# A vision transformer layer on one core: patch embedding in 6 steps of 128 rows instead of 8 of 112, and image loads apart from each other

### What is the reference?

```python
# patches: (B, 196, 768), a patch is 3 channels x 16 rows x 16 columns
h = einsum('bnd,de->bne', patches, W1) + b1          # 768 -> 192
h = gelu(layernorm(h) * ln_w + ln_b)
h = einsum('bnd,de->bne', h, W2) + b2
h = concatenate([cls_tok, h], axis=1)                # 197 tokens
h = h + causal_attention(layernorm(h))               # 12 heads of 16
h = h + attention_with_routed_lora(layernorm(h))     # 8 experts, top 2, rank 16
```

### Which lines change?

The six steps use 128 rows each: rows 0 to 63 are loaded, the third channel a second time shifted by 8 columns, and three VectorE copies fill rows 64 to 127. The bias comes by a bf16 matmul of its own, with the bias cut into three bf16 parts at the start. An image has four loads, and each of the eight of a pair stands at a place of its own in GpSimd's order. Most fills move from VectorE to GpSimd. The orders of all engines are new. The diff, cut to its core:

```diff
-        w1_s = sb("w1_s", [SHIFT + XR, QH, D])
+        w1_s = sb("w1_s", [128, STEPS, D])
+        b1_s = sb("b1_s", [65, D], BF16)
+        ones_b = sb("ones_b", [65, HALF], BF16)
-        xb = sb("xb", [SHIFT + XR, 2, GRID, IMG])
+        xb = sb("xb", [128, 2, GRID, IMG])
...
-                pool.dma_start(xb[PATCH * c:PATCH * (c + 1), b, :, :], img[c]).then_inc(x_in[b].sem, 16)
+                skip = QH if c == CHANNELS else 0
+                pool.dma_start(xb[PATCH * c:PATCH * (c + 1), b, :, 0:IMG - skip],
+                               img[min(c, 2), :, :, skip:IMG]).then_inc(x_in[b].sem, 16)
...
-                for q in range(QH):
-                    mm = pe.matmul(ps[0:HALF, 6 + b, a * D:(a + 1) * D],
-                                   xb[:, b, 7 * a:7 * a + 7, q:q + PATCH * (GRID - 1) + 1:PATCH],
-                                   w1_s[:, q, :], start=(q == 0), stop=(q == QH - 1))
+                dst = ps[0:HALF, 6 + b, a * D:(a + 1) * D]
+                pe.matmul(dst, ones_b[:, :], b1_s[:, :], start=True, stop=False)
+                for q in range(STEPS):
+                    mm = pe.matmul(dst, xb[:, b, 7 * a:7 * a + 7, q:q + PATCH * (GRID - 1) + 1:PATCH],
+                                   w1_s[:, q, :], start=False, stop=(q == STEPS - 1))
...
-                dst = xb[SHIFT:SHIFT + XR, b, :, :].rearrange("p g (j q) -> p g j q", q=PATCH)[:, :, :, 0:QH]
-                src = xb[0:XR, b, :, :].rearrange("p g (j q) -> p g j q", q=PATCH)[:, :, :, QH:PATCH]
-                dve.tensor_copy(dst, src).then_inc(x_copied[b].sem, 1)
+                px = xb[:, b, :, :].rearrange("p g (j q) -> p g j q", q=PATCH)
+                dve.tensor_copy(px[64:96, :, :, 0:6], px[0:32, :, :, 6:12])
+                dve.tensor_copy(px[96:128, :, :, 0:4], px[0:32, :, :, 12:16])
+                dve.tensor_copy(px[96:128, :, :, 4:6], px[32:64, :, :, 6:8]).then_inc(x_copied[b].sem, 1)
```

GpSimd's loads, after (the head of its body, and the places of the others):

```diff
-                    load_x(i3, 0, 0)
-                    load_x(i3, 0, 1)
-                    load_x(i3, 0, 2)
-                if live(i2):
-                    rsqrt(0, i2, 0)
-                if live(i1):
-                    zero(i1, 0, 0)
-                    zero(i1, 0, 1)
-                if live(i3):
-                    load_x(i3, 1, 0)
-                    load_x(i3, 1, 1)
-                    load_x(i3, 1, 2)
+                    cut_lo(1, i0, 2)
+                    zero(i1, 0, 0)
+                    zero(i1, 0, 1)
+                    zero(i1, 1, 0)
+                    zero(i1, 1, 1)
+                    rsqrt(0, i2, 0)
+                    zero(i1, 2, 0)
+                    zero(i1, 2, 1)
+                    load_x(i3, 0, 0)
+                    zero(i1, 3, 0)
+                    load_x(i3, 0, 1)
+                    load_x(i3, 1, 0)
+                    rsqrt(0, i2, 1)
...
                     rsqrt(1, i2, 1)
+                    load_x(i3, 1, 1)
                     keep(1, i0)
+                    load_x(i3, 0, 2)
...
                     keep(0, i2)
+                    load_x(i3, 0, 3)
                     rsqrt(2, i1, 1)
+                    load_x(i3, 1, 2)
...
                     cut_lo(1, i1, 1)
+                    load_x(i3, 1, 3)
                     cut_mid(1, i1, 2)
-                    cut_lo(1, i1, 2)
```

Of the other orders the prediction speaks of the row maxima of the first layer on TensorE (`turn_max`) and of VectorE's copy of image 0:

```diff
                     qk2_start(i1, 2, ((rest_done[1], i1, 1),))
+                    turn_max(0, i2, 0, ((hwT_copied, i1, 2),))
                     pass1(0, i2, 7, 1, ((max_done[0], i2, 6),))
+                    pass1(0, i2, 8, 0, ((max_done[0], i2, 7),))
                     qk2(i1, 2)
-                    pass1(0, i2, 8, 0, ((max_done[0], i2, 7),))
-                    turn_max(0, i2, 0, ((hwT_copied, i1, 2),))
                     pass1(0, i2, 9, 1, ((max_done[0], i2, 8),))
...
                     norm(2, i1, 1)
+                    copy_x(i3, 0)
                     choose1(i1)
```

More of the change, by code:

```diff
@@ L45 @@
 XR = CHANNELS * PATCH
-SHIFT = 64
+STEPS = 6
 EXPERTS, RANK = 8, 16
@@ L182, in vit_tower @@
         weights_in = cnt("weights_in", 0)
-        bias_row = cnt("bias_row", 0)
+        b1_in = cnt("b1_in", 0)
+        b1_cut = cnt("b1_cut", 0)
+        ones_set = cnt("ones_set", 0)
         init_done = cnt("init_done", 0)
         wait_held = cnt("wait_held", 0)
-        x_in = [cnt(f"x_in{b}", CHANNELS * 16) for b in range(2)]
+        x_in = [cnt(f"x_in{b}", (CHANNELS + 1) * 16) for b in range(2)]
         x_copied = [cnt(f"x_copied{b}", 1) for b in range(2)]
@@ L477, in body @@
                 if live(i1):
-                    zero(i1, 1, 1)
-                    zero(i1, 2, 0)
-                    zero(i1, 2, 1)
+                    zero(i1, 3, 1)
+                    zero(i1, 4, 0)
                 if live(i2):
@@ L517, in body @@
                     cut_lo(1, i1, 1)
+                if live(i3):
+                    load_x(i3, 1, 3)
+                if live(i1):
                     cut_mid(1, i1, 2)
-                    cut_lo(1, i1, 2)
             for i in range(-3, LOOP_FROM):
                 body(i)
+                if i == -3:
+                    fills = [(gT[:, :, :], 0.0), (V[0][:, :, :, :], 0.0), (V[1][:, :, :, :], 0.0),
+                             (mx[:, :, :, :], 0.0), (comb[:, :, :], 1.0), (O[0][:, :, :], 1.0), (O[1][:, :, :], 1.0),
+                             (lg[:, :, :], 0.0), (Ks[0][SR:SR + PARTS, :, :], 1.0), (Ks[1][SR:SR + PARTS, :, :], 1.0),
+                             (nT2[:, :, :], 1.0), (P[:, :, :], 0.0),
+                             (V[0][:, :, :, HD:HD + 1], 1.0), (V[1][:, :, :, HD:HD + 1], 1.0),
+                             (packed[0][:, :, :], 1.0), (packed[1][:, :, :], 1.0)]
+                    assert len(fills) == N_INIT
+                    for k, (dst, value) in enumerate(fills):
+                        pool.memset(dst, value).then_inc(init_done.sem, 1)
+                        pool.wait_ge(init_done.sem, k + 1)
             with pool.Fori(LOOP_FROM, LOOP_TO) as i:
@@ L754, in body @@
                 i2 = i + 2
-                i3 = i + 3
                 if live(i2):
-                    patch(i2, 0, 1)
+                    patch(i2, 0, 0, ((rest_done[1], i0, 3), (rest_done[0], i1, 3),))
                 if live(i_1):
@@ L764, in body @@
                 if live(i2):
-                    patch(i2, 1, 0, ((rest_done[1], i0, 2), (v_copied[0], i1, 2),))
-                    turn_h0(i2, 0)
+                    patch(i2, 0, 1)
                 if live(i1):
                     pass2(0, i1, 1, 0, 0, ((exp_done[0], i1, 1),))
+                    pass2(0, i1, 1, 1, 1, ((exp_done[0], i1, 2),))
+                    av(0, i1, 0, ((av_copied[1], i_1, 5), (hwT_copied, i0, 2),))
+                if live(i2):
+                    patch(i2, 1, 0, ((rest_done[1], i0, 2), (v_copied[0], i1, 2),))
+                if live(i1):
+                    pass2(0, i1, 2, 0, 0, ((exp_done[0], i1, 3),))
+                    pass2(0, i1, 2, 1, 1, ((exp_done[0], i1, 4),))
+                    av(0, i1, 1, ((mT_copied[0], i1, 2),))
+                    pass2(0, i1, 3, 0, 0, ((exp_done[0], i1, 5),))
+                if live(i2):
+                    turn_h0(i2, 0)
+                if live(i0):
+                    pass1(1, i0, 0, 1, ((exp_done[0], i1, 6), (exp_done[1], i_1, 10),))
                 if live(i2):
@@ L771, in body @@
                 if live(i1):
-                    pass2(0, i1, 1, 1, 1, ((exp_done[0], i1, 2),))
+                    pass2(0, i1, 3, 1, 0, ((exp_done[0], i1, 7),))
+                if live(i0):
+                    pass1(1, i0, 1, 1, ((max_done[1], i0, 1),))
                 if live(i2):
@@ L775, in body @@
                 if live(i1):
-                    av(0, i1, 0, ((av_copied[1], i_1, 5), (hwT_copied, i0, 2),))
-                    pass2(0, i1, 2, 0, 0, ((exp_done[0], i1, 3),))
-                    pass2(0, i1, 2, 1, 1, ((exp_done[0], i1, 4),))
+                    av(0, i1, 2, ((av_copied[0], i1, 1),))
+                    pass2(0, i1, 4, 0, 0, ((exp_done[0], i1, 8),))
+                    av(0, i1, 3, ((av_copied[0], i1, 2),))
+                    pass2(0, i1, 4, 1, 1, ((max_done[1], i0, 2), (exp_done[0], i1, 6),))
+                    pass2(0, i1, 5, 0, 0, ((exp_done[0], i1, 9),))
+                if live(i2):
+                    turn_h0(i2, 1)
+                if live(i1):
+                    pass2(0, i1, 5, 1, 1, ((exp_done[0], i1, 10),))
                 if live(i0):
-                    v2(i0, 0, ((h1_copied, i2, 1), (rest_done[1], i0, 3),))
-                    pass1(1, i0, 0, 0, ((exp_done[0], i1, 5), (exp_done[1], i_1, 11),))
+                    pass1(1, i0, 2, 0, ((exp_done[0], i1, 11), (exp_done[1], i_1, 12),))
                 if live(i1):
[L783 to L794, removed]
                     av(0, i1, 4, ((av_copied[0], i1, 3),))
                 if live(i0):
[L797 to L802, removed]
+                    pass1(1, i0, 3, 1, ((exp_done[0], i1, 12), (max_done[1], i0, 2),))
                 if live(i1):
@@ L806, in body @@
```

(114 more changed lines are left out.)

175 lines of the change are left out of this document (79 added, 96 removed).

### Where does the old version spend its time?

One profiled execution on the slowest core, in us unless ns is written; L12 is line 12 of the kernel. 1 busy time (PEld: TensorE's weight loads), 2 busy tenths in 40 slices (PEclk: granted clock), 3 DMA queues, 4 the chain that ended last, 5 costly groups with the idle time before them and its releaser, 6 DMA issues. The chain is left out here.

```text
span 4979.0 us, 127158 instructions
## 1 busy us (share of the span) xinstructions
PE 4620.7 (93%) x41344; PEld 3756.8 (75%) x41344; DVE 3096.4 (62%) x7253; ACT 2408.9 (48%) x4414; POOL 1868.4 (38%) x2948
## 2 busy tenths in 40 slices
PE   5899999999999999999999999999999999999996
PEld 4677777777777777777777777777777777777774
DVE  4556666666666666666656656656666666666653
ACT  1444544544544544554554555445445455455452
POOL 2333443443433433433433433433333434333331
PEclk8899999999999999999999999999999999999997
DMA  3344444444544544544544544554444444444431
GB/s 65 67 87 89 86 86 88 88 85 87 89 84 86 89 85 86 88 87 84 89 87 85 89 87 84 89 88 80 88 90 81 88 89 84 87 89 86 86 80 41
DMA packets 504371, 419.97 MB, mean 84 GB/s; under 512 B 115646, under 2 KB 485445, under 8 KB 504318
## 3 DMA queue, kind: packets, MB, share of 16 engines
q1 hardware_dynamic: 468798, 337.86, 32.7%
q0 software_dynamic: 24576, 77.09, 12.7%
q10 hardware_dynamic: 10944, 4.33, 0.5%
HBM read 118.61 MB, written 21.80 MB: 28 GB/s over the span
## 5 line engine op out<-in xcount | busy, mean ns | idle before, releaser
L1185 DVE TENSOR_REDUCE mx<-ps 98x4 f32<-98x788 f32 (+2 forms) x1536 | 1288.1, 870 | 579.9 <-PE ps L695 575.8
L990 ACT ACTIVATE P<-ps 99x788 f32<-99x788 f32 (+2 forms) x1536 | 1082.2, 742 | 218.9 <-PE ps L722 195.2
L541 PE MATMUL ps<-w_s,xb 112*98 112x192 f32 x4096 | 774.2, 343 | 34.1 <-DVE xb L1268 33.7
L722 PE MATMUL ps<-Qs,Ks 99*99 99x197 bf16 (+2 forms) x6144 | 665.8, 245 | 134.9 <-DMA Qs<-mT 97.7
L695 PE MATMUL ps<-Ks,Qs 96*98 96x197 bf16 (+2 forms) x6144 | 738.2, 243 | 54.1 <-DVE mx L1185 30.8
L722 PEld LDWEIGHTS ps<-Qs,Ks 99*99 99x99 bf16 (+1 forms) x6144 | 534.5, 127 | 329.5 <-issue 205.9
L413 POOL CAST parts<-rest 128x396 bf16<-128x396 f32 x384 | 197.7, 515 | 1544.4 <-DVE rest L1178 1544.4
L541 PEld LDWEIGHTS ps<-w_s,xb 112*98 112x98 f32 x4096 | 721.7, 258 | 59.5 <-issue 53.3
L695 PEld LDWEIGHTS ps<-Ks,Qs 96*99 96x99 bf16 (+1 forms) x6144 | 550.9, 126 | 132.6 <-DVE mx L1185 80.5
L743 PE MATMUL ps<-P,V 128*32 128x197 f32 x12288 | 614.9, 318 | 37.6 <-POOL P L450 33.9
L980 ACT ACTIVATE O<-ps 128x197 f32<-128x197 f32 x768 | 258.2, 336 | 636.1 <-PE ps L743 626.6
(11 more groups left out here) (99 smaller groups left out, 6539.7 us busy)
## 6 DMA issues: line engine op xcount, KB each, us to landing
Qs<-parts SPq DMA_DIRECT2D x768, 99.0 KB, 3.3
Ks<-parts SPq DMA_DIRECT2D x768, 99.0 KB, 3.5
xb<-in_x POOLq DMA_DIRECT2D x384, 196.0 KB, 7.3
Qs<-parts SPq DMA_DIRECT2D x768, 49.5 KB, 2.7
Ks<-parts SPq DMA_DIRECT2D x768, 49.5 KB, 2.3
packed<-O SPq DMA_DIRECT2D x512, 74.2 KB, 2.7
spread<-inv_dram SPq DMA_DIRECT2D x512, 74.2 KB, 2.3
out<-outb SPq DMA_DIRECT2D x256, 73.5 KB
```

The lines of the kernel that those rows point to most:

```text
L541: mm = pe.matmul(ps[0:HALF, 6 + b, a * D:(a + 1) * D], xb[:, b, 7 * a:7 * a + 7, q:q + PATCH * (GRID - 1) + 1:PATCH], w1_s[:, q, :], start ...
L722: mm = pe.matmul(ps[0:r, 2 * z + h // 2, c0 + lo:c0 + TOK], Ks[s][0:SR + PARTS, hd, tile_cols(2 * b + a)], Qs[s][0:SR + PARTS, hd, image_c ...
L990: nc.scalar.activation(dst, score_slot(z, ROWS[a], lo, TOK - lo), ACT.Exp, scale=SCALE).then_inc(exp_done[s].sem, 1)
L1185: dve.tensor_reduce(mx[0:ROWS[a], b, a, GH * g:GH * (g + 1)].rearrange("p (k h) -> p k h", k=2), score_slot(z, ROWS[a], 0, keys), AX_X, AL ...
```

### What were the times without the change?

| | before |
|---|---|
| time, median of 3 runs | 4968.14 us (4965.29 to 4977.56) |
| the profiled execution: time, span | 4980.65 us, 4979.0 us |
| busy TensorE, its weight loads | 4620.7 us (93%), 3756.8 us (75%) |
| busy VectorE, ScalarE, GpSimd | 3096.4 (62%), 2408.9 (48%), 1868.4 us (38%) |
| TensorE busy from 2000 to 3000 us | 945.0 us |
| granted TensorE clock, 1000 to 4800 us | 0.99 of full speed |

### What was expected?

The prediction took TensorE, busy 93% of the span, to bound the kernel: 4968 us less 150 for shorter patch blocks less 20 for waits gives about 4798 us, range 4710 to 4880.

### Faster or slower?

The edit saved 6.3% of the run time.

The kernel after takes 4657.51 us (median of 4 runs, 4650.24 to 4660.02), the kernel before 4966.91 us (4965.29 to 4977.56). The ratio is 0.9365, 95% interval 0.9354 to 0.9376: 309 us less, twice the 150 us that the shorter patch blocks were to save.

What follows compares the result with a forecast made beforehand.

Steps and rivals of the forecast that it cites:

- The work of the patch blocks: On TensorE, six steps for eight and a bias matmul: about 0.6 us less a block, 150 us (140 to 160) over 256 blocks.
- That this work would shorten the time nearly one for one: TensorE, busy 93% of the span, bounds the kernel, so work taken off it should shorten the time almost equally.
- the term for the waits: TensorE's waits, 97.7 us for row maxima and 33.9 us for masking: the new orders gain 20 us net.
- That the loads and copies lie off the path: Longer copies add some 65 us on VectorE (62% busy), more loads 72 us on GpSimd (38% busy), both off the path.
- the way to a slower time that the forecast named: Loads or copies hold VectorE or GpSimd: 64 pairs wait 3 us more, losing 190 us, about 5010 us; slower has chance 0.06.

### Why was the prediction right in its direction and too small by half?

**The main cause.** Of the 309 us, the new orders of the engines give 209 us and the new patch layout 103 us on top of them: with the new orders and the old layout put back the kernel took 4760.4 us, beside 4969.8 before and 4657.5 after. Most of the orders' gain is waiting that ended: TensorE was idle for 320 us before, and for 185 us with the new orders and the old layout. Its largest single piece is the wait for the DMA that brings the row maxima of the scores, 97.7 us before and under 2 us with the new orders. The rest is 67 us by which the other matmuls follow each other faster, and 13 us less before the first matmul (all three from the profiled executions).

**The work of the patch blocks** was forecast as 150 us (140 to 160) less on TensorE, the bias matmul at 0.09 us. Right: 739.7 us became 582.0, 158 us less, and the bias matmul takes 0.08 us.

**That this work would shorten the time nearly one for one** was wrong, in both ways. With the old orders the new layout alone made the kernel slower, 5154.6 us for 4969.8. With the new orders it gave 103 of 158 us, since about 35 us of idle time and 14 us on the other matmuls came in its place. The likely reason is that TensorE's work also hides the chains of the other engines: as it went, TensorE's idle time rose from 320 to 462 us in the old orders and from 185 to 220 us in the new. In the old orders, 0.6 us less in each block and a fourth load in front of the maxima made a wait of at most 1.9 us into one of up to 3.8 us in each pair, 181.9 us in all; these runs do not part the shorter blocks from the fourth load. With the loads one by one at other places that wait was under 3 us, or fell mostly on the second layer's maxima (56.8 us in all), and the new layout was still slower than before, 5071.0 and 5048.5 us. So that the change came out faster at all is owed to the orders and not to the saving that the forecast built on; as far as the forecast goes, the direction was luck in part.

**The step that failed** is the term for the waits, the 20 us that the new orders were to give back beside the 150. It was far too small: the orders alone were worth 209 us, and in the change as a whole TensorE's idle time fell by 101 us, the same other matmuls took 53 us less and the two ends of the span 10 us less. The reason behind it does not hold either. The forecast put the wait for the row maxima down to too little work between the turning of the maxima and their reader, and took only some of its 97.7 us as gain. The trace of before had it otherwise: the maxima's DMA of 13.9 KB was issued behind three image loads of 196 KB, and its first packet started after theirs had ended, together with the last ones of three 99 KB DMAs of SyncE that the loads had slowed: 7.5 us to landing where 1.8 us are enough. With the loads moved elsewhere and the old orders kept, the DMA landed after 2.1 to 2.2 us in three kernels, and TensorE waited for it under 3 us in all in each of them. No run moved the turning of the maxima alone.

The clock is a smaller part of the miss. In the run of the layout alone, products behind a wait of 2.99 us started 0.64 us apart that otherwise start 0.33 us apart, that is at 1.2 in place of 2.4 GHz, and a wait there cost more than its length. In the change itself the half-clock stretches went from 231 to 202 us, and of the 53 us on the other matmuls some 23 are the clock's. That is an estimate: those that start in half-clock stretches took 170.2 us before and 124.3 us after, and half of the difference is counted. The other 30 us are closer succession at full clock, and no run shows their cause. The Trainium skill (TensorE: Matmul & The Clock Gate, section "Why this matters for your kernels") warns that gaps between bursts of matmuls bring the clock down; the trace of the layout alone agrees, with a half-clock stretch at 59 of 62 such waits.

**That the loads and copies lie off the path** is shown in part for the changed kernel, and does not hold in general. The copies came out at 1.68 us an image for the forecast's 1.5, a load at the forecast's 0.56 us. TensorE waits for no image data there after the start. But VectorE waits 137.0 us for it, in 65 waits, and 8.0 us with the old layout in the same orders; whether this belongs to the 35 us of idle time that came with the layout, no run shows. With the changed kernel's four loads of an image put together again, and nothing else, it took 4850.5 us, 193 us more: four loads hold GpSimd for 2.4 us, the masking behind them comes late, and TensorE's wait for it rises from 14.3 to 110.0 us. That is the way to a slower time that the forecast named and priced at 190 us. The equal number is luck: it came from 64 waits of 3 us, and measured were 97 us more idle time and 100 us more on the other matmuls, with 428 us of half clock in place of 202. In the changed kernel no two loads of one image follow each other directly.

**What of the orders does it.** The six loads one by one behind the last masking, away from the small DMAs, with their copies moved behind them and all else as before, gave 87 us (4888.6 us). At the changed kernel's places, again in the kernel before, they gave nothing (4968.9 us, a masking was held up). Image 0's loads alone moved behind the first two maskings lost 74 us (5043.9 us; the DMA of the second layer's softmax sums still landed after 6.5 us, and VectorE and TensorE waited behind it). So what a place of the loads is worth depends on the rest of the orders, and the other 122 us of the orders' gain are not put down to single moves here. Nor is it shown what the new layout would do in the old orders without any wait that its loads make; in each of the three runs with it one was left.

### What carries over to other kernels?

Before work is taken off the busiest engine, look at which chains it hides: with 3% less work on TensorE this kernel became 1.4 to 3.6% slower, by where the loads stood, until the other orders were changed with it. Large loads issued just ahead of a small, urgent DMA delayed it here by some 5 us, though they came from another queue, and a load issued by an engine that also computes delayed what stood behind it in that engine's order; look for the first packet of the small DMA and not only for its size. Where a wait is followed by a lower granted clock, price it with the pace of the matmuls behind it as well.

### What was not expected of the hardware?

- A DMA of 13.9 KB on ScalarE's queue had its first packet 6.7 us after its issue when three loads of 196 KB from GpSimd's queue were issued before it, and 7.4 us with four; 1.4 us in the changed kernel, with none just before it. Packets of SyncE's DMAs that were issued earlier ran between those of the loads meanwhile, and the small DMA began as the last of them did.
- The granted clock made some waits dearer than their length. From 2000 to 4000 us it was 0.99 on average before, 1.00 after, and 0.95 with the layout alone, where 63 waits of about 3 us each went with 189 us more on the other matmuls.
- Order alone took 4.3% off a kernel whose TensorE was already busy 93% of its span.
